# An FFN stage written as an unrolled pipeline with DMA transposes, in a fused cross-attention and FFN kernel

## What was changed

The FFN's loops are unrolled. Its x and hidden tiles are transposed by DMA from SyncE's queue, where TensorE transposed and ScalarE evacuated before. Gate and up have a bank for each of their three chunks, down has the other two, and x (four places), hidden, output and scale buffers are doubled. One maximum runs over the whole hidden row. Both rounding passes of the hidden tile are ScalarE's, and the clips to -128 and 127 are left out, as the scale comes from the row's own maximum. The x tiles of the FFN start at slots 66 to 69 of the last core, on loads issued earlier, and its LayerNorm factors are made in pieces from the last head on; the last two tiles are added by VectorE straight from the bank. All inverse roots are made on VectorE by a bit shift, a reciprocal and three Newton steps. GpSimd makes a first all-reduce of a constant at its start. In the heads of batches 1 to 3 the transpose of the ternary weight is issued after the third pair of k weights, and its store after the fourth.

```diff
-        f_x = buf[:, 0, :]
-        f_xr = buf[:, 1, :]
-        f_xq = buf[:, 2, 0:256].bitcast(BF16)
-        f_xqt = buf[:, 2, 256:512].bitcast(BF16)
         f_sg = carve(F, F32)
-        f_h = carve(F, F32)
+        f_h = [carve(F, F32) for _ in range(2)]
         f_h2 = carve(F, F32)
-        f_hq = carve(F, BF16)
-        f_hqt = carve(F, BF16)
-        f_y = carve(512, F32)
-        f_d = wide[:, 0, :]
+        f_y = [carve(512, F32) for _ in range(2)]
+        f_d = wide[:, 0:2, :]
+        f_hq = [pt_flat.bitcast(BF16)[:, r * F:(r + 1) * F] for r in range(2)]
+        f_hqt = [pt_flat.bitcast(BF16)[:, (2 + r) * F:(3 + r) * F] for r in range(2)]
...
-                sp.wait_ge(s_tern, 2 * b)
-                sp.dma_start_transpose(f_turned.rearrange("p (m r) -> p m r", r=P), f_tern).then_inc(s_ttr, 16)
                 sp.wait_ge(s_qk, 32 * b + 20)
                 load(WK, 2)
                 load(WKI, 2)
-                sp.wait_ge(s_ttr, 16 * b)
-                sp.dma_start(ffn_t[w, :, :], f_turned).then_inc(s_tst, 16)
+                sp.wait_ge(s_tern, 2 * b)
+                sp.dma_start_transpose(f_turned.rearrange("p (m r) -> p m r", r=P), f_tern).then_inc(s_ttr, 16)
                 sp.wait_ge(s_qk, 32 * b + 24)
                 load(WK, 3)
                 load(WKI, 3)
+                sp.wait_ge(s_ttr, 16 * b)
+                sp.dma_start(ffn_t[w, :, :], f_turned).then_inc(s_tst, 16)
...
+                    if u == 40 and b == NB - 1:
+                        sp.wait_ge(s_qk, 32 * b + 16)
+                        sp.dma_start(x_first, x_mid[0]).then_inc(s_xfirst, 16)
...
+            def turn_x(t):
+                sp.wait_ge(s_fxq, t + 1)
+                wait(sp, s_gu, 3 * (t - 3))
+                sp.dma_start_transpose(f_xqt[:, t % 4, :].rearrange("p (m r) -> p m r", r=P), f_xq[:, t % 2, :])\
+                  .then_inc(s_fxt[t % 4], 16)
+
+            def turn_hidden(t):
+                sp.wait_ge(s_hq, t + 1)
+                wait(sp, s_y, t - 1)
+                sp.dma_start_transpose(f_hqt[t % 2].rearrange("p (m r) -> p m r", r=P), f_hq[t % 2])\
+                  .then_inc(s_ht[t % 2], 16)
+
+            def store_out(t):
+                sp.wait_ge(s_fy, t + 1)
+                sp.dma_start(out_view[t], f_y[t % 2]).then_inc(s_fout[t % 2], 16)
+
             xall_b = xall.rearrange("p (b t) n -> p b t n", b=NB)
             x_mid_b = x_mid.rearrange("b p t n -> p b t n")
-            sp.dma_start(x_first, x_mid_b[:, 0]).then_inc(s_xfirst, 16)
             sp.wait_ge(s_raw, NB * NU)
             sp.dma_start(w1t, ffn_t[0, :, :]).then_inc(s_fw[0], 16)
             sp.dma_start(w3t, ffn_t[1, :, :]).then_inc(s_fw[1], 16)
+            turn_x(0)
+            sp.wait_ge(s_pv, NB * H)
+            sp.dma_start(xall_b[:, 0:NB - 1], x_mid_b[:, 0:NB - 1]).then_inc(s_xall[0], 16)
+            turn_x(1)
             sp.wait_ge(s_op, 16 * NB - 8)
             sp.dma_start(w2t, ffn_t[2, :, :]).then_inc(s_fw[2], 16)
-            sp.wait_ge(s_pv, NB * H)
-            sp.dma_start(xall_b[:, 0], x_mid_b[:, 0]).then_inc(s_xall[0], 16)
-            sp.dma_start(xall_b[:, 1:NB - 1], x_mid_b[:, 1:NB - 1]).then_inc(s_xall[1], 16)
-            sp.wait_ge(s_lnm, 8 * NB)
-            sp.dma_start(xall_b[:, NB - 1], xres[:, :, :]).then_inc(s_xall[2], 16)
-            with sp.Fori(0, TILES) as t:
-                rwait(sp, s_fy, t + 1 + CR1)
-                sp.dma_start(out_view[bass.ds(t, 1)].rearrange("t p n -> (t p) n"), f_y).then_inc(s_fout, 16)
-            sp.wait_ge(s_fout, 16 * TILES + 1)
...
+                    store_out(t - 3)
+            for r in range(2):
+                sp.wait_ge(s_fout[r], 16 * (TILES // 2))
...
-            def norm_root(r, count):
-
-                pool.wait_ge(s_ssr, count)
-                pool.tensor_tensor(r[:, 1, :], r[:, 0, :], minus_half[:, :], ALU.pow).then_inc(s_sqn, 1)
...
-                rwait(pool, s_fa, (t + 1) * FA_PER)
-                rwait(pool, s_fxq, t + CR1)
-                pool.tensor_scalar(f_xr, f_x, fhs[:, 0:1], MAGIC, ALU.mult, ALU.add).then_inc(s_fxr, 1)
-                rwait(pool, s_fxr, t * 2 + 1 + CR1)
-                pool.tensor_scalar(f_xr, f_xr, MAGIC + 127.0, MAGIC - 128.0, ALU.min, ALU.max).then_inc(s_fxr, 1)
-                rwait(pool, s_fxr, t * 2 + 2 + CR1)
-                rwait(pool, s_fxe, t + CR1)
-                pool.tensor_scalar(f_xq, f_xr, MAGIC, None, ALU.subtract).then_inc(s_fxq, 1)
+                pool.wait_ge(s_fxs, t + 1)
+                pool.tensor_scalar(f_x[:, t % 2, :], f_x[:, t % 2, :], fxs[:, 2, t:t + 1], MAGIC, ALU.mult, ALU.add)\
+                    .then_inc(s_fxr, 1)
+                pool.wait_ge(s_fxr, t + 1)
+                if t >= 2:
+                    pool.wait_ge(s_fxt[(t - 2) % 4], 16 * ((t - 2) // 4 + 1))
+                pool.tensor_scalar(f_xq[:, t % 2, :], f_x[:, t % 2, :], MAGIC, None, ALU.subtract).then_inc(s_fxq, 1)
...
+                if inside(t - 3) and t - 3 < LAST_ADD:
                     final(t - 3)
...
-                    if b == NB - 1 and s == FFN_SLOT:
-                        ffn_start()
+                    if b == NB - 1 and s >= FFN_SLOT and s < FFN_SLOT + FFN_AHEAD + 1:
+                        x_norm(s - FFN_SLOT)
...
+            def hidden_round(t):
+
+                act.wait_ge(s_hs, t + 1)
+                wait(act, s_hq, t)
+                act.activation(f_h2, f_h[t % 2], ACT.Identity, scale=fhm[:, 2, t:t + 1], bias=magic[:, 0:1])\
+                   .then_inc(s_hr, 1)
+
+            def hidden_whole(t):
+
+                act.wait_ge(s_hr, t + 1)
+                if t >= 2:
+                    act.wait_ge(s_ht[t % 2], 16 * (t // 2))
+                act.activation(f_hq[t % 2], f_h2, ACT.Identity, bias=unmagic[:, 0:1]).then_inc(s_hq, 1)
             def down_scaled(t):
                 act.wait_ge(s_y, t + 1)
-                rwait(act, s_fy, t + CR1)
-                act.activation(f_d, bank[7], ACT.Copy, scale=ffac[:, 2, bass.ds(t, 1)]).then_inc(s_fyr, 1)
-
-            act.activation(warm[:, :], tiny[:, :], ACT.Square)
+                wait(act, s_fy, t - 1)
+                act.activation(f_d[:, t % 2, :], down_bank(t), ACT.Copy, scale=ffac[:, 2, t:t + 1])\
+                   .then_inc(s_fyr, 1)
...
+            def inverse_root(y, x, r, w):
+
+                step(dve.tensor_scalar(r.bitcast(U32), x.bitcast(U32), 1, None, ALU.logical_shift_right))
+                step(dve.tensor_scalar(r, r, 0.9714 * 2.0 ** 63.5, None, ALU.mult))
+                step(dve.reciprocal(y, r))
+                for _ in range(3):
+                    step(dve.tensor_tensor(w, y, y, ALU.mult))
+                    step(dve.scalar_tensor_tensor(out=r, in0=w, scalar=-0.5, in1=x, op0=ALU.mult, op1=ALU.mult))
+                    step(dve.scalar_tensor_tensor(out=y, in0=r, scalar=1.5, in1=y, op0=ALU.add, op1=ALU.mult))
...
+                    if b == NB - 1 and j == 12:
+                        layernorm_factors(0)
...
-                    if b == NB - 1 and s == FFN_SLOT + 1:
-                        ffn_start()
+                    if b == NB - 1 and FFN_SLOT < s <= FFN_SLOT + FFN_AHEAD:
+                        x_scale(s - FFN_SLOT - 1)
...
+            def hidden_scale(t):
+
+                dve.wait_ge(s_h, 3 * t + 3)
+                step(dve.tensor_reduce(fhm[:, 0, t:t + 1], f_h[t % 2], AX.X, ALU.max, apply_absolute_value=True))
+                step(dve.tensor_scalar(fhm[:, 1, t:t + 1], fhm[:, 0, t:t + 1], EPS_Q, 1.0 / 127.0, ALU.max, ALU.mult))
+                dve.reciprocal(fhm[:, 2, t:t + 1], fhm[:, 1, t:t + 1]).then_inc(s_hs, 1)
+                step(dve.tensor_scalar(ffac[:, 2, t:t + 1], msc[:, 2:3], fhm[:, 1, t:t + 1], None, ALU.mult))
+
+            def last_add(t):
+
+                dve.wait_ge(s_y, t + 1)
+                dve.wait_ge(s_fy, t)
+                dve.wait_ge(s_fout[t % 2], 16 * (t // 2))
+                dve.scalar_tensor_tensor(out=f_y[t % 2], in0=down_bank(t), scalar=ffac[:, 2, t:t + 1], in1=xrow(t),
+                                         op0=ALU.mult, op1=ALU.add).then_inc(s_fy, 1)
...
-                dve.tensor_scalar(f_h2, f_h, fhs[:, 1:2], MAGIC, ALU.mult, ALU.add).then_inc(s_hr, 1)
-                rwait(dve, s_hr, 2 * t + 1 + CR1)
-                dve.tensor_scalar(f_h2, f_h2, MAGIC + 127.0, MAGIC - 128.0, ALU.min, ALU.max).then_inc(s_hr, 1)
...
+            def gate_up(t):
+
+                pe.wait_ge(s_fxt[t % 4], 16 * (t // 4 + 1))
+                for f, (c0, n) in enumerate(FCH):
+                    if t == 0 and f == 1:
+                        pe.wait_ge(s_olo, NB * H)
+                    if t == 0 and f == 2:
+                        pe.wait_ge(s_res, 16 * NB)
+                    wait(pe, s_h, 3 * (t - 1) + f + 1)
+                    for dst, w in ((gate_bank(f), w1t), (up_bank(f), w3t)):
+                        for k in range(NK):
+                            mm = pe.matmul(dst[:, 0:n], f_xqt[:, t % 4, k * P:(k + 1) * P],
```

(110 more changed lines are left out.)

225 lines of the change are left out of this document (68 added, 157 removed).

## The program it belongs to

```python
# x: (4, 512, 512); ctx: (4, 512, 512); 16 heads of 128; hidden 1408
def rms_norm(x, s): return x * rsqrt(mean(square(x), -1) + 1e-6) * s
def sdpa(q, k, v):
    return softmax(q @ k.T / sqrt(128)) @ v            # per head
def xattn(x, ctx):
    img, txt = ctx[:, :257], ctx[:, 257:]
    q = rms_norm(x @ q_w + q_b, nq_s)
    out = sdpa(q, rms_norm(txt @ k_w + k_b, nkt_s), txt @ v_w + v_b) \
        + sdpa(q, rms_norm(img @ ki_w + ki_b, nki_s), img @ vi_w + vi_b)
    return out @ o_w + o_b
def act_quant(x):                                       # per row
    s = 127 / clip(max(abs(x), -1), 1e-5)
    return clip(round(x * s), -128, 127) / s
def weight_quant(w):                                    # ternary, one scale
    s = 1 / clip(mean(abs(w)), 1e-5)
    return clip(round(w * s), -1, 1) / s
def bitlinear(x, w): return act_quant(x) @ weight_quant(w).T
x = x + xattn(layernorm(x), ctx)
h = silu(bitlinear(ln(x), w1)) * bitlinear(ln(x), w3)   # ln(x) = layernorm(x)
return x + bitlinear(h, w2)
```

## The kernel as it stood

| quantity | value |
|---|---|
| median of three runs | 1347.59 us |
| profiled execution | 1348.93 us, span 1347.1 us |
| granted TensorE clock, mean | 0.969 of full |
| busy | PE 90%, DVE 82%, ACT 69%, POOL 39% |
| 1140 to 1170 us | PE busy 28.13 of 30 us |
| 1170 to 1200 us (the FFN starts) | PE 18.89, DVE 18.47, ACT 12.10 of 30 us |
| 1200 to 1250 us (FFN) | PE 44.29, DVE 43.63, ACT 35.94, POOL 24.85 of 50 us; clock 0.98; DMA share 0.06 |
| 1320 to 1347.1 us (its end) | PE 17.47, DVE 12.06, ACT 11.55 of 27.1 us |
| DMA transpose of 128x512 two-byte (256 times) | issuing 1.24 us, 3.4 us to landing |
| DMA transpose of 128x5632 two-byte (3 times) | issuing 6.60 us, 8.5 us to landing |
| power of 128x4 on GpSimd | 1.04 us |

### Its profile

The page is one execution under the profiler, slowest core; times in us unless marked ns, Lnnn a source line. Parts: engine busy times, 40 slices in busy tenths (PEclk is TensorE's granted clock), DMA queues, the critical chain, the costliest instruction groups (busy, mean ns, idle before and its releaser), DMA issues.

```text
span 1347.1 us, 22568 instructions
## 1 busy us (share of the span) xinstructions
PE 1209.7 (90%) x6487; PEld 631.6 (47%) x6503; DVE 1100.5 (82%) x2969; ACT 923.2 (69%) x2077; POOL 518.9 (39%) x1020
## 2 busy tenths in 40 slices
PE   4976289999998999999989999999999999968886
PEld 2465144444446744344467443444674444434443
DVE  5897669999658699997685999976858999678885
ACT  6999938876176578772775787726746877357774
POOL 1332115555123445551233455512343555224541
PEclk8987699999999999999999999999989999989999
DMA  9759569897746479988465799875556996910001
GB/s 353 274 213 392 207 221 198 188 211 145 214 163 181 188 198 194 219 157 217 185 166 214 191 193 219 157 199 194 159 238 169 208 188 126 301 48 31 23 31 40
DMA packets 347744, 249.60 MB, mean 185 GB/s; under 512 B 291153, under 2 KB 308177, under 8 KB 336370
## 3 DMA queue, kind: packets, MB, share of 16 engines
q1 hardware_dynamic: 347368, 248.22, 68.2%
q10 hardware_dynamic: 266, 0.08, 0.0%
HBM read 138.91 MB, written 36.86 MB: 130 GB/s over the span
## 4 chain that ended last, share of the span: by engine, by line
PE 37%; DVE 23%; issue 14%; ACT 7%; POOL 3%; DMA 2%; SPq 2%; DVEq 0%; POOLq 0%; ACTq 0%
PE psum L1799 12%; PE psum L1801 11%; PE psum L1800 11%; DVE ring L1632 4%; ACT ring L1095 4%; POOL snmax L865 2%; DVE ring L1616 2%; DVE qt L1740 2%; DVE qt L1711 1%; SPq L661 1%; PE psum L2028 1%; DVE qt L1738 1%; DMA ws<-w_split 1%; DVE xres L1582 1%; DVE acc_q L1427 1%
## 5 line engine op out<-in xcount | busy, mean ns | idle before, releaser
L1095 ACT ACTIVATE ring<-ring,snmax 128x257 f32<-128x257 f32 (+1 forms) x512 | 254.7, 499 | 108.7 <-POOL snmax L865 108.7
L1799 PE MATMUL psum<-xc,ws 128*128 128x255 f16 (+2 forms) x768 | 243.7, 317 | 41.0 <-issue 13.4
L1800 PE MATMUL psum<-xc,ws 128*128 128x255 f16 (+2 forms) x768 | 243.7, 317 | 0.0
L1801 PE MATMUL psum<-xc,ws 128*128 128x255 f16 (+2 forms) x768 | 243.4, 317 | 0.0
L1616 DVE CUSTOM_DVE_ANT_0 ring<-psum,rob,rq 128x257 f32<-128x257 f32 (+1 forms) x512 | 225.2, 477 | 3.0 <-PE psum L1801 3.0
L1632 DVE SCALAR_TENSOR_TENSOR ring<-ring,srp 128x257 f16<-128x257 f32 (+1 forms) x512 | 222.9, 480 | 0.4 <-ACT ring L1104 0.3
L865 POOL TENSOR_SCALAR snmax<-smax 128x2 f32<-128x2 f32 x256 | 85.3, 333 | 244.1 <-DVE smax L1616 243.9
L875 POOL TENSOR_SCALAR ring<-ring,srec 128x255 f16<-128x255 f32 x256 | 140.9, 550 | 25.1 <-DMA pt<-ring 0.9
L1104 ACT ACTIVATE ring<-ring,srp 128x257 f16<-128x257 f32 x256 | 127.7, 499 | 1.5 <-POOL srp L871 1.5
L1799 PEld LDWEIGHTS psum<-xc,ws 128*128 128x128 f16 x768 | 77.8, 101 | 83.0 <-issue 34.7
L1799 PE MATMUL psum<-pt,vt 128*128 128x512 f16 x256 | 97.0, 379 | 7.7 <-DMA pt<-ring 6.7
(11 more groups left out here) (260 smaller groups left out, 2583.0 us busy)
## 6 DMA issues: line engine op xcount, KB each, us to landing
ws<-w_split SPq DMA_DIRECT2D x50, 1024.0 KB, 6.3
ws<-w_split SPq DMA_DIRECT2D x60, 512.0 KB, 5.3
w_split<-ws SPq DMA_DIRECT2D x16, 1024.0 KB, 5.5
w_split<-pt SPq DMA_DIRECT2D x8, 1024.0 KB, 9.0
vt<-in_L_ffn_w_dram SPq DMA_DIRECT2D x8, 704.0 KB, 9.1
ffn_t<-vt SPq DMA_DIRECT2D x3, 1408.0 KB, 11.0
qt<-in_L_xattn_q_w_dram SPq DMA_DIRECT2D x8, 512.0 KB, 9.5
vt<-in_ctx_dram SPq DMA_DIRECT2D x4, 1024.0 KB, 6.0
```

What stands on the lines that cost most here:

```text
L1095: e = act.activation(exps(n)[:, c0:c1], exps(n)[:, c0:c1], ACT.Exp, bias=snmax[:, n % 8, k:k + 1], accum_out=ssum[:, n % 8, k:k + 1])
L1799: pe.matmul(dst, lh, rh, start=first, stop=False)
L1800: pe.matmul(dst, lh, rl, start=False, stop=False)
L1801: return pe.matmul(dst, ll, rh, start=False, stop=last)
```

## A guess before measuring

VectorE was taken to bound the FFN, TensorE after the change. 1347.6 - 30 - 3 - 5 - 12 + 2 = 1299.6 us; TensorE nearer 7.1 us a tile gives 3 more, so 1297, range 1284 to 1311.

## Timing with the edit

Run time went down by 2.5%.

The changed kernel takes 1313.38 us (median of four runs, 1311.70 to 1315.11) against 1347.71 us before: 34.3 us less, ratio 0.9748 with a 95% interval of 0.9730 to 0.9767. The forecast was 1297 us with a range of 1284 to 1311, so the direction held and the gain was over-estimated by 16 us.

The account below looks back on a forecast made before the run.

Parts of the forecast that it names:

- the FFN's tile period: FFN, sixteen tiles: TensorE becomes the limit at about 7.3 us a tile, 1.85 us less each, 30 us in all.
- VectorE's two rounding passes: FFN: both 1,408-wide passes leave VectorE, which with merged maxima falls to about 6 us a tile; the second alone 1.49 us.
- the DMA transposes hide: FFN: the hidden tile's transpose lands in about 4 us, hidden behind two tiles of gate/up.
- The case in which one shared queue would take 10 us a tile: FFN: transposes, x loads and stores sharing one queue make it 13 us longer, kernel about 1362 us; chance of slower 0.03.
- the start of the FFN: Where the FFN starts TensorE idles 11 of 30 us; earlier x tiles and six banks return about 8.
- 3 for a load: FFN's start: the 3 MB load of x_mid ahead of the next transposes takes back 3 us.
- the first tiles have no down product: FFN's first two tiles: no down behind them, so 3 us more gain.
- The ternary transpose: Heads of batches 1 to 3: behind the k weights it costs nothing, saving 3 x 4.0 = 12 us.
- The inverse roots: One GpSimd step of 1.04 us and four short ones swapped for twelve of about 0.2 us: +2 us in all.

## Review

### Why the prediction was right in direction and too high in its gain

**The main cause of the gain** is the FFN's tile period. It fell from 9.18 us, set by VectorE, to 7.13 us, TensorE's own pace, and over 16 tiles that is 16 x 2.05 = 32.8 us. TensorE is busy 50.01 of 50.01 us in the steady part, where it was busy 48.52 of 55.05 with 15 transposes a tile among its work. The forecast had 7.1 to 7.3 us a tile and up to 33 us in all: the size was right. Its reason was only partly so. It gave VectorE's two rounding passes the largest part of the load that had to go. Put back on VectorE they cost the kernel 4.4 us (1317.80 us), four gate/up banks in place of six cost nothing (1313.59), and both together 7.5 (1320.92), at 7.76 us a tile. The rest of the old period is 1.4 us, and so is the fall of VectorE's work, 8.09 to 6.67 us a tile. It is a clip pass of 1.76 us that takes 0.89 in the new schedule, and three maxima with a merge (2.2 us) that became one of 1.62. VectorE's relief could not have done it alone: TensorE waited for VectorE only 1.0 us of the 9.18, and its own row of 8.15 us came down to 7.13 with the 15 transposes gone. No run tried the transposes by themselves. That the clip became faster because GpSimd no longer works beside it is argued from the rows, and no run shows it.

**That the DMA transposes hide was right.** They land in 3.5 to 3.6 us against an estimate of 4, and in the steady tiles TensorE waits for none. The case in which one shared queue would take 10 us a tile did not come.

**The step that failed by most is the start of the FFN.** The forecast gave back 8 us of TensorE's idling there, less 3 for a load, and 3 more because the first tiles have no down product. Measured, the FFN as a whole gave 29.5 us, 3.3 less than its tile period alone accounts for, so the 8 us expected of these steps did not come. First, most of the idle time counted (1.3, 1.6 and 7.0 us) lay behind the first gate/up matmul, inside the FFN's filling, and the new pipeline has filling gaps of its own: TensorE waits 3.1 and 3.4 us ahead of two down products, 1.3 us ahead of a gate/up, and runs the two down products at a granted clock of 0.58 and 0.59 (4.2 and 4.1 us for 2.5). Second, most of those gaps come from the order in SyncE's queue. The transpose of a hidden tile that was ready at 1206.3 us was issued at 1213.5, behind the transpose of the x tile four further on, which VectorE's block of statistics (5.5 us) had made late. With the hidden transpose issued first the kernel took 1305.96 us, 7.4 less; with the statistics spread over four tiles 1307.95, 5.4 less. The last tile's tail was hardly shortened either: from the end of its gate/up to the end of the kernel it took 19.2 us before (1327.95 to 1347.1) and takes 18.5 after (1291.06 to 1309.6).

**The ternary transpose was under-priced.** The forecast gave 3 x 4.0 = 12 us for moving it behind the k weights, the length of the waits. It took 3.99 us for the wait, where TensorE stood 4.7, 4.3 and 4.4 us in the kernel before. With only this move undone the kernel took 1330.48 us, so it is worth 17. The wait has a second half: behind waits of 3.9 to 4.0 us in that kernel, TensorE ran for some 4 us at a mean granted clock of 0.56 to 0.65, which costs 1.3 to 1.7 us more each time.

**The inverse roots were priced by their own steps, and cost a wait instead.** The forecast put +2 us for twelve short steps on VectorE. Counting both, the heads should have given 10 us; by the last batch's k-norm diagonal (1010.64 to 1002.94 us) they gave 7.7, although the ternary move alone is worth 17. The rest went to a wait that was not foreseen. In each head GpSimd stops for 7 to 8 us ahead of its first arithmetic instruction, at a change of its configuration. In the kernel before that was the power for the q norm, and the stop lay in part under TensorE's wait for the k weights. With the power gone it comes at the bias addition, later in the head, nothing else stands meanwhile, and TensorE waits 2.2, 3.5 and 4.8 us at the k-norm sum and then runs slow (0.51 behind the third). That the missing power moved the stop is read from the traces; no run put the power back. With faster instructions in place of the 12 bias additions of these heads the kernel took 1301.88 us, 11.5 less, though the stop stayed. A small instruction that draws the stop into the q units removed those waits but cost 16 us there. Less work on VectorE ahead of the stop left the waits of the first two heads at 2.3 and 2.9 us.

In the terms of the sum, by the two traces: the tile period 32.8 us (33 expected), the FFN's start and tail -3.3 (8 expected), everything ahead of it 8.0 (10 expected, with two larger amounts of opposite sign in it). Together 37.5 us of span. The medians differ by 34.3: the two profiled executions took 1348.93 and 1311.70 us, one above the median before and the fastest after.

### What to carry to other kernels

Price a wait of TensorE with what follows it: three waits of 4 us cost 17 us here, because a stretch at the lower clock came behind each. In an in-order queue, put first what the bound engine needs next; a transfer for a tile four further on, late for a reason of its own, held up one that was ready. Before a small operation is taken off an engine, look at what else happens at that instruction: here a stop of 7 us came with the first arithmetic operation behind an all-reduce, wherever that was, and taking the small operation away only moved the stop to where it was in the way.

### What the runs showed of the hardware

- GpSimd stood 6.8 to 10.3 us ahead of its first tensor_tensor or tensor_scalar behind a partition_all_reduce, and casts in between went through, most in 0.6 to 1.1 us, a few in up to 2.2. The stop followed that instruction in four arrangements (power, bias addition, multiplication, a 128x1 addition).
- An all-reduce behind other work has a stop too: 5.8 to 6.1 us in these heads, in the kernel before and after alike.
- After a wait of 4.8 us at the k-norm sum (995.0 to 998.5 us: TensorE busy 0.28 of 3.5) the granted clock was 0.51 for the next 4.5 us:

```profile
995.00:998.50 3.50, 0.28 (x3) 0.28 (x3) 3.17 (x6) 0.00 (x0) 0.00 (x0) 1.00 0.02 5
998.50:1003.00 4.50, 4.50 (x15) 2.31 (x16) 2.76 (x15) 0.00 (x0) 0.00 (x0) 0.51 0.00 0
```

- VectorE's additions of 128x512 f32 took 0.68 us alone, 1.09 us beside GpSimd's casts and multiplications, and up to 1.75 us beside GpSimd's additions.
- A DMA transpose of a 128x1408 two-byte tile took 1.4 us to issue, and landed 3.5 to 3.6 us after its issue began.
